# Four edits to an eight-core retention and attention kernel: turns by chunk, a smaller first load, one product for two tiles, a bias added by the output product

## The chip, the cores and the metric

The kernel runs on the 8 cores of one Trainium2 chip. Every core works on its own 4 of 32 sequences, and no core talks to another. The metric is the device time of one launch in microseconds, that of the slowest core; the table below gives the median of several runs.

## What is computed

The first half of the reference is a two-layer retention network, applied to X of 32 sequences of 256 tokens with 128 features. Its result is added to X and normalised, and a second block (attention with 32 heads of 4 features, then an expert network of one expert for each core) follows. The part that the change touches is this:

```python
Q = _apply_xpos(jnp.einsum('bld,hde->bhle', X, Wq), sc, sin, cos, False)
K = _apply_xpos(jnp.einsum('bld,hde->bhle', X, Wk), sc, sin, cos, True)
...
Yn = (Y - mu) * jax.lax.rsqrt(var + EPS)
Yn = Yn * gn_w.reshape(HEADS, 1, HV)[None] + gn_b.reshape(HEADS, 1, HV)[None]
Yc = jnp.transpose(Yn, (0, 2, 1, 3)).reshape(b, l, VD)
G = X @ W_G
gate = G * jax.nn.sigmoid(G)
return gate * Yc @ W_O
...
for i in range(LAYERS):
    Y = _msr(_layernorm(X, ln1_w[i], ln1_b[i]), ...) + X
    h = _layernorm(Y, ln2_w[i], ln2_b[i])
    h = jax.nn.gelu(h @ ffn_w1[i] + ffn_b1[i], approximate=False)
    X = h @ ffn_w2[i] + ffn_b2[i] + Y
```

## The kernel before

A core's 4 sequences are two units (u = 0 and 1) of 512 tokens, each four chunks of 128 tokens. A retention pass of one unit through one layer is 42 numbered steps; two units times two layers make four passes. Each engine has its own program, and all five are written from one list of pieces, `order()`: the steps of unit 1 in order, and the table `BEHIND` says how many steps of unit 0 stand before each of them. Inside an engine the order is as written; between engines there are only semaphores. The attention that follows runs in 36 slots over 32 tiles, with TensorE (PE), VectorE (DVE) and ScalarE (ACT) in a fixed interleaving.

The steps of a pass that matter here, in order:

- Normalise (`normalise`, L190): DVE writes `xh` in four instructions, one for each chunk, after GpSimd (POOL) has made the inverse root (L184). The semaphore is raised after the fourth.
- Turn (`turn`, L488): PE transposes the four chunks into one PSUM bank; ACT copies the bank to `hT` (L794 in the first norm, L827 in the second) with scale and bias.
- K and Q (L506): four products of 512 columns. DVE rotates them (L1048, L1049, L1052) and makes `q_own` (L1070).
- V and gate (L493, L513): ACT takes the tanh, DVE makes `gate` (L1074).
- Scores (L456) in pairs, each masked by DVE into `prob` (L1084; its eight tiles are `scratch`, `rot_a`, `rot_b`, `xh` and `resb`), then the products with V (L467), and the cross term (L477) that completes y in a PSUM bank.
- Group norm: ACT squares y (L818) and copies it to SBUF (L820); PE sums (L545); ACT takes the root; DVE inverts it (L1090) and spreads it (L1092); PE transposes that (L551); DVE makes z in two instructions, spread times gain times y (L1098), then plus bias times gate (L1101).
- Output: PE multiplies z by W_O (also L493, `project`), DVE adds the input (L1105), and the second norm, its turn, and the feed-forward products (L564 and L571) follow.

While the two units are in their scores, POOL fills the operands of the later attention with constants (`set_ones(l)`, once for each layer): `q_rows` (L945), `k_rows` (L946) and `v_ones` (L947, L949). It starts when ACT and DVE have written `q_own` of unit 1 (`even_done`, `odd_done`).

The weights come in four packs by DMA from the SP queue, in the order x of unit 0, first, x of unit 1, second, third, fourth. The first holds the identity, the norm columns and the weights of Q and K of both layers. DVE's first instruction that reads it is the cast `ident_bf`, which stands ahead of the first `normalise`:

```python
if tuple(at) == (0, 0, NORM_1):
    dve.wait_ge(loaded[0], 16)
    nc.vector.tensor_copy(ident_bf[:], ident)
```

In the attention, once for every two slots, `turn_max` builds `q_less` in a bank: two products of 256 columns bring two query tiles in (L602), four of 128 columns add the maxima (L607).

Of the kernel before, what the change touches and what calls it, by code (L numbers as in the profile page):

```python
# [15 lines left out]
P = 128  # L16
D = 128
# [118 lines left out]
FIRST = [("ident", (P,)), ("ln", (4, LAYERS)), ("wqk", (4, LAYERS, P))]  # L136
SECOND = [("xpos", (4, L)), ("mask", (P,)), ("own", (2,)), ("block", (P,)), ("mean", (RH,)), ("wv", (LAYERS, D)),
# [49 lines left out]
def normalise(nc, dve, src, dst, mv, rstd, rstd_done, n, done, chunks=NC):  # L187
# [4 lines left out]
    last.then_inc(done, 1)  # L192


def build(nc, out, x, packs):
    with ExitStack() as ctx:
# [79 lines left out]
        squares, y, zT = rot_a, rot_b, hT  # L276
        roots = rot_a
        y_gained = xh
# [6 lines left out]
        def each(name, shape):  # L285
# [21 lines left out]
        y_mm, squared, y_done, var_mm, g_sd, g_root, roots_done, spread_mm, y_scaled, z_done = sems(  # L307
            "y_mm squared y_done var_mm g_sd g_root roots_done spread_mm y_scaled z_done")
# [138 lines left out]
        def _(pe):  # L447
# [49 lines left out]
            def retention(u, l, s):  # L497
                n = pass_no(u, l)
                if s == TURN_1:
                    pe.wait_ge(n1_done, n)  # L500
                    turn(B(u, 0), lambda c: xh[u][:, c], n1_turn)
                for i in range(2):
                    if s == PROJECT[i]:
                        pe.wait_ge(n1_hT, n)
                        for j, b in enumerate((K_BANK, Q_BANK)[i]):
                            m = nc.tensor.matmul(B(u, b)[:], w["wqk"][:, 2 * i + j, l], hT[u][:], start=True, stop=True)  # L506
# [46 lines left out]
                if s == O:  # L553
                    if l == 0:
                        pe.wait_ge(loaded[2], 16)
                    pe.wait_ge(z_done, n)
                    project(B(u, 0), zT[u], w["wo"][:, l], o_mm)
                if s == TURN_2:
                    pe.wait_ge(n2_done, n)
                    turn(B(u, 1), lambda c: xh[u][:, c], n2_turn)  # L560
# [15 lines left out]
            def prepare(u, what):  # L576
                if what == "turn":
                    pe.wait_ge(xh_done, u + 1)
                    turn(TURN_BANK[u], lambda c: xh[u][:, c], x_turn)
# [9 lines left out]
            def turn_max(g):  # L589
# [716 lines left out]
```

## Time and profile before

| | us |
|---|---|
| median of 3 runs | 279.72 (279.56 to 279.82) |
| the profiled execution | 279.27 |
| its longest core, first to last instruction (core 5) | 277.5 |
| its shortest core (core 4) | 272.5 |
| PE busy in core 5 | 241.8 (87%) |
| DVE busy in core 5 | 182.5 (66%) |
| ACT busy in core 5 | 134.6 (49%) |
| POOL busy in core 5 | 72.9 (26%) |

What lies around the longest core's span is 279.27 - 277.5 = 1.8 us. Retention takes about the first 140 us, attention with its experts the rest. A row of the timeline gives the start, the length, the engine and line, the operation with output and inputs, and in brackets how long the engine was idle before it and what ended that. A busy PE is modelled and is not PE at its peak.

### The profile page before, as it was taken

The numbers are of one execution on the slowest core, as the hardware profiler recorded it, in microseconds if no ns is written. First come the engines' busy times: TensorE is split into PE (matmuls) and PEld (weight loads), VectorE is DVE, ScalarE is ACT, GpSimd is POOL, SyncE is SP. The second block draws the span as 40 slices with busy tenths as digits, with TensorE's granted clock in tenths as the row PEclk, the third lists the DMA queues.
The fourth block names the chain that finished last, engine by engine and source line by source line (L and its number), as shares of the span: only waits on it lengthen the run. The fifth ranks groups of instructions, "written<-read, shape, count | busy, mean of one in ns | idle before, by whom it ended". The sixth has DMA issues, their size and how long they took to land.

```text
span 277.5 us, 5350 instructions; the slowest of 8 cores (272.5 to 277.5 us)
## 1 busy us (share of the span) xinstructions
PE 241.8 (87%) x2100; PEld 136.1 (49%) x2100; DVE 182.5 (66%) x399; ACT 134.6 (49%) x246; POOL 72.9 (26%) x124
## 2 busy tenths in 40 slices
PE   0699797878989899599998998999999999999990
PEld 0357566463745677366654343443433444432690
DVE  1678856454197753845255889999899899910235
ACT  2133031513243030443724157997899699776820
POOL 6103923031011940332560311221113111110003
PEclk9999997795999975779999999999999999999998
DMA  6940000000000000000053331000000000000002
GB/s 142 289 177 1 2 2 0 0 2 0 0 1 0 2 2 0 1 1 2 0 143 87 103 96 31 0 4 2 2 0 4 2 2 0 2 2 0 0 2 76
DMA packets 5160, 8.22 MB, mean 30 GB/s; under 512 B 912, under 2 KB 4240, under 8 KB 5008
## 3 DMA queue, kind: packets, MB, share of 16 engines
q1 hardware_dynamic: 4736, 7.56, 9.6%
q10 hardware_dynamic: 400, 0.33, 0.5%
q8 instruction: 17, 0.28, 0.5%
q14 instruction: 7, 0.06, 0.1%
HBM read 4.21 MB, written 0.52 MB: 17 GB/s over the span
## 4 chain that ended last, share of the span: by engine, by line
PE 71%; DVE 16%; ACT 3%; issue 3%; POOL 3%; DMA 2%; POOLq 0%; DVEq 0%; SPq 0%; ACTq 0%
PE bank L662 11%; PE bank L644 11%; PE bank L506 6%; PE bank L484 5%; PE bank L456 4%; PE bank L493 4%; PE bank L564 4%; DVE xh L190 4%; PE bank L571 3%; PE bank L704 3%; PE bank L626 3%; PE bank L488 3%; PE bank L467 3%; DMA pack<-first 2%; PE bank L602 2%
## 5 line engine op out<-in xcount | busy, mean ns | idle before, releaser
L1131 DVE TENSOR_REDUCE mx<-bank 128x2 f32<-128x512 f32 x128 | 81.4, 685 | 7.9 <-PE bank L626 7.0
L875 ACT ACTIVATE prob_a<-bank 128x512 f32<-128x512 f32 x128 | 71.5, 597 | 18.7 <-PE bank L644 15.8
L626 PE MATMUL bank<-k_rows,q_rows 32*128 32x256 bf16 x256 | 42.3, 272 | 0.3 <-issue 0.3
L662 PE MATMUL bank<-prob_a,v_ones 128*32 128x256 f32 x512 | 40.7, 391 | 0.5 <-ACT prob_a L875 0.5
L644 PE MATMUL bank<-q_less,k_rows 32*128 32x256 bf16 x256 | 39.8, 271 | 0.9 <-DVE mx L1131 0.9
L644 PEld LDWEIGHTS bank<-q_less,k_rows 32*128 32x128 bf16 x256 | 12.5, 92 | 36.2 <-ACT prob_a L875 20.2
L987 POOL CAST m_part<-mx 128x16 bf16<-128x16 f32 x16 | 4.0, 253 | 69.4 <-DVE mx L1131 69.4
L818 ACT ACTIVATE rot_a<-bank 128x512 f32<-128x512 f32 x4 | 2.4, 597 | 37.1 <-PE bank L477 37.1
L488 PE MATMUL bank<-pack,xh 128*128 128x128 f32 x40 | 7.7, 325 | 13.9 <-DVE xh L190 13.7
L564 PE MATMUL bank<-hT,pack 128*128 128x512 f32 x32 | 18.7, 739 | 0.9 <-ACT hT L827 0.9
L506 PE MATMUL bank<-hT,pack 128*128 128x512 f32 x32 | 17.4, 684 | 1.6 <-ACT hT L794 1.6
L456 PE MATMUL bank<-q_own,k_rot 32*128 32x256 f32 x128 | 17.0, 422 | 1.7 <-DVE scratch L1084 1.1
L626 PEld LDWEIGHTS bank<-k_rows,q_rows 32*128 32x128 bf16 x256 | 14.7, 92 | 6.4 <-DVE mx L1131 4.0
L182 POOL TENSOR_TENSOR var<-mv,eps 128x4 f32<-128x4 f32 x10 | 2.0, 200 | 59.1 <-DVE mv L175 59.1
L832 ACT ACTIVATE scratch<-bank,pack 128x512 f32<-128x512 f32 x16 | 11.0, 687 | 12.9 <-PE bank L564 12.8
L662 PEld LDWEIGHTS bank<-prob_a,v_ones 128*32 128x32 f32 x512 | 10.2, 108 | 14.2 <-issue 9.3
L571 PE MATMUL bank<-pack,scratch 128*128 128x128 f32 x128 | 16.0, 277 | 0.2
L571 PEld LDWEIGHTS bank<-pack,scratch 128*128 128x128 f32 x128 | 15.2, 192 | 1.6 <-issue 1.0
L190 DVE TENSOR_SCALAR xh<-res,mv,rstd 128x128 f32<-128x128 f32 x24 | 11.4, 534 | 6.0 <-POOL rstd L184 6.0
L493 PEld LDWEIGHTS bank<-pack,hT 128*128 128x128 f32 x80 | 12.2, 226 | 5.5 <-issue 3.7
L484 PE MATMUL bank<-zeros 128*128 128x512 f32 x28 | 14.9, 630 | 0.0
L493 PE MATMUL bank<-pack,hT 128*128 128x128 f32 x80 | 13.3, 320 | 1.1 <-DVE hT L1101 1.1
(130 smaller groups left out, 406.1 us busy)
## 6 DMA issues: line engine op xcount, KB each, us to landing
q_rows<-part_a SPq DMA_DIRECT2D x24, 64.0 KB, 2.0
pack<-third SPq DMA_DIRECT2D x1, 1286.0 KB, 13.8
k_rows<-part_a SPq DMA_DIRECT2D x19, 64.0 KB, 2.0
pack<-second SPq DMA_DIRECT2D x1, 901.0 KB, 10.6
pack<-fourth SPq DMA_DIRECT2D x1, 835.0 KB, 15.3
pack<-first SPq DMA_DIRECT2D x1, 580.0 KB, 5.9
x<-x SPq DMA_DIRECT2D x2, 256.0 KB, 5.3
k_rows<-part_a ACTq DMA_DIRECT2D x5, 64.0 KB, 2.1
```

Source lines behind the costliest of these rows:

```text
L190: last = nc.vector.tensor_scalar(dst[:, c], src[:, c], mv[:, c, 0:1], rstd[:, c:c + 1], ALU.subtract, ALU.mult)
L456: m = nc.tensor.matmul(out, k_rot[u][rows_of(g), t0:t0 + P], q_own[u][rows_of(g), s, :, c * P:(c + 1) * P], start=True, stop=True)
L484: nc.tensor.matmul(unread[:], zeros[:, 0:P], zeros[:], start=True, stop=True)
L493: t = nc.tensor.matmul(chunk(dst, c), chunk(src, c), weights, start=True, stop=True)
L506: m = nc.tensor.matmul(B(u, b)[:], w["wqk"][:, 2 * i + j, l], hT[u][:], start=True, stop=True)
L564: nc.tensor.matmul(B(u, F_BANK[f])[:], w["w1"][:, l, f * P:(f + 1) * P], hT[u][:], start=True, stop=True).then_inc(f1_mm, 1)
L571: t = nc.tensor.matmul(chunk(B(u, 2), c), chunk(hidden[u][:, f], c), w["w2"][:, l, f], start=(f == 0), stop=(f == NF - 1))
L626: m = nc.tensor.matmul(A_BANK[(a * QUADS + j) % 3][:, i * L:(i + 1) * L], q_rows[u][rows_of(j), t, q0:q0 + P], k_rows[u][rows_of(j), t, s ...
L644: m = nc.tensor.matmul(B_BANK[place["exp", T, f] % RING][:, i * L:(i + 1) * L], k_rows[u][rows_of(j), t, k0:k0 + P], q_less[T // MT % 2][r ...
L662: m = nc.tensor.matmul(PV_BANK[rows_of(j), a * L:(a + 1) * L], v_tile(u, 2 * s + k, t, j), prob_a[T % 2][:, j, k], start=(t == 0 and k == ...
L875: nc.scalar.activation(prob_a[T % 2][:, b_head(f)].rearrange("p k q -> p (k q)"), B_BANK[place["exp", T, f] % RING][:], ACT.Exp, scale=AE ...
L1131: nc.vector.tensor_reduce(mx[a // TILES][:, :, a % TILES, j], A_BANK[(a * QUADS + j) % 3][:].rearrange("p (q k) -> p q k", q=2), AX.X, ALU.max
```

## The change

Four edits, and one that goes with the second.

1. `normalise` raises its semaphore after each chunk (`by_chunk=True`) in all norms that feed a turn, and `turn` waits for each chunk before its transpose.
2. The first pack holds the Q and K weights of layer 0 only (`wqk0`), 128x648 instead of 128x1160 floats; those of layer 1 (`wqk1`) go to the head of the second, which grows by the same 512 columns. The cast `ident_bf` moves from after NORM_1 to after ROTATE[1] of unit 0, where DVE waits for the third pack.
3. `turn_max` brings its two query tiles in with one product of 512 columns.
4. The group norm's bias: `z = gate * (norm + bias)` is split. DVE makes `bias_gated` = gate times bias (into `hT`) right behind `gate`, and `y_gated` = y times gate from the PSUM bank in place of ACT's copy; z becomes one instruction, spread times gain times `y_gated` (into `xh`). PE adds four products of `bias_gated` with W_O ahead of the four of z, into the same bank. The wait of the first scores is for `bias_ready`.

```diff
-FIRST = [("ident", (P,)), ("ln", (4, LAYERS)), ("wqk", (4, LAYERS, P))]
-SECOND = [("xpos", (4, L)), ("mask", (P,)), ("own", (2,)), ("block", (P,)), ("mean", (RH,)), ("wv", (LAYERS, D)),
+FIRST = [("ident", (P,)), ("ln", (4, LAYERS)), ("wqk0", (4, P))]
+SECOND = [("wqk1", (4, P)), ("xpos", (4, L)), ("mask", (P,)), ("own", (2,)), ("block", (P,)), ("mean", (RH,)), ("wv", (LAYERS, D)),
...
     for c in range(chunks):
         last = nc.vector.tensor_scalar(dst[:, c], src[:, c], mv[:, c, 0:1], rstd[:, c:c + 1],
                                        ALU.subtract, ALU.mult)
-    last.then_inc(done, 1)
+        if by_chunk:
+            last.then_inc(done, 1)
+    if not by_chunk:
+        last.then_inc(done, 1)
...
-            def turn(dst, src, done, chunks=NC):
+            def turn(dst, src, done, chunks=NC, made=None, n=0):
                 for c in range(chunks):
+                    if made is not None:
+                        pe.wait_ge(made, (n - 1) * chunks + c + 1)
                     t = nc.tensor.transpose(chunk(dst, c), src(c), ident)
...
                 if s == PAIR_0:
                     pe.wait_ge(rotated[1], n)
-                    pe.wait_ge(gate_done, n)
+                    pe.wait_ge(bias_ready, n)
...
                 if s == O:
...
+                    for c in range(NC):
+                        nc.tensor.matmul(chunk(B(u, 0), c), chunk(bias_gated[u], c), w["wo"][:, l], start=(c == 0),
+                                         stop=False, skip_group_check=True)
                     pe.wait_ge(z_done, n)
-                    project(B(u, 0), zT[u], w["wo"][:, l], o_mm)
+                    for c in range(NC):
+                        t = nc.tensor.matmul(chunk(B(u, 0), c), chunk(zT[u], c), w["wo"][:, l], start=False, stop=True,
+                                             skip_group_check=True)
+                    t.then_inc(o_mm, 1)
...
-                for k in range(MT):
-                    nc.tensor.matmul(bank_of[:, k * L:(k + 1) * L], ident_bf[:],
-                                     q_rows[u][:, t0 + k, s * L:(s + 1) * L], start=(k == 0), stop=False,
-                                     skip_group_check=True)
+                nc.tensor.matmul(bank_of[:].rearrange("p (k q) -> p k q", k=MT), ident_bf[:],
+                                 q_rows[u][:, t0:t0 + MT, s * L:(s + 1) * L], start=True, stop=False,
+                                 skip_group_check=True)
...
-                if s == KEEP_Y:
-                    nc.scalar.activation(y[u][:], B(u, Y_BANK)[:], ACT.Copy).then_inc(y_done, 1)
...
                     nc.vector.scalar_tensor_tensor(gate[u][:], gate_t[u][:], 1.0, B(u, 3)[:], ALU.add, ALU.mult
                                                    ).then_inc(gate_done, 1)
+                    dve.wait_ge(gate_done, n)
+                    nc.vector.tensor_scalar(bias_gated[u][:], gate[u][:], w["gn"][:, 1, l:l + 1], None, ALU.mult
+                                            ).then_inc(bias_ready, 1)
...
+                if s == KEEP_Y:
+                    dve.wait_ge(squared, n)
+                    nc.vector.tensor_tensor(y_gated[u][:], B(u, Y_BANK)[:], gate[u][:], ALU.mult).then_inc(y_done, 1)
...
-                    nc.vector.scalar_tensor_tensor(flat(y_gained[u]), B(u, 3)[:], w["gn"][:, 0, l:l + 1], y[u][:],
-                                                   ALU.mult, ALU.mult).then_inc(y_scaled, 1)
-                    dve.wait_ge(y_scaled, n)
-                    nc.vector.scalar_tensor_tensor(zT[u][:], flat(y_gained[u]), w["gn"][:, 1, l:l + 1], gate[u][:],
-                                                   ALU.add, ALU.mult).then_inc(z_done, 1)
+                    nc.vector.scalar_tensor_tensor(zT[u], B(u, 3)[:], w["gn"][:, 0, l:l + 1], y_gated[u][:],
+                                                   ALU.mult, ALU.mult).then_inc(z_done, 1)
```

The programs' rows below have the line of the kernel they are from; the same instruction has another line in the changed kernel (L1074 is L1079, L1084 is L1092, L493 of the output is L561 and L565), and `x4` means four in a row. A number behind a tile's name is its unit or bank.

DVE, layer 0, from `q_own` of unit 1 to its and unit 0's first masks, before:

```order
L1070 TENSOR_SCALAR q_own1<-q_rot1,pack1 128x2x256
L1074 SCALAR_TENSOR_TENSOR gate1<-gate_t1,bank7 128x512
L1084 TENSOR_TENSOR scratch0<-bank0,pack1 128x512
L1084 TENSOR_TENSOR scratch0<-bank2,pack1 128x512
L1078 TENSOR_TENSOR state0<-bank1,pack1 128x256
```

The same place in the changed kernel:

```order
L1075 TENSOR_SCALAR q_own1<-q_rot1,pack1 128x2x256
L1079 SCALAR_TENSOR_TENSOR gate1<-gate_t1,bank7 128x512
L1082 TENSOR_SCALAR hT1<-gate1,pack2 128x512
L1092 TENSOR_TENSOR scratch0<-bank0,pack1 128x512
L1092 TENSOR_TENSOR scratch0<-bank2,pack1 128x512
L1086 TENSOR_TENSOR state0<-bank1,pack1 128x256
```

`bias_gated` of unit 1 (in `hT1`) stands between the gate and the masks of unit 0.

DVE, layer 0, from the second norm of unit 0 to z of unit 1, before:

```order
L190 TENSOR_SCALAR xh0<-res0,mv0,rstd0 128x128 x4
L1090 RECIPROCAL g_stat1<-g_stat1 128x32
L1092 COPY rot_a1<-g_stat1 128x512
L1098 SCALAR_TENSOR_TENSOR xh1<-bank7,pack2,rot_b1 128x512
L1101 SCALAR_TENSOR_TENSOR hT1<-xh1,pack2,gate1 128x512
L1105 TENSOR_TENSOR res1<-bank4,x11 128x512
```

And changed:

```order
L190 TENSOR_SCALAR xh0<-res0,mv0,rstd0 128x128 x4
L1098 TENSOR_TENSOR rot_b1<-bank5,gate1 128x512
L1101 RECIPROCAL g_stat1<-g_stat1 128x32
L1103 COPY rot_a1<-g_stat1 128x512
L1109 SCALAR_TENSOR_TENSOR xh1<-bank7,pack2,rot_b1 128x512
L1113 TENSOR_TENSOR res1<-bank4,x11 128x512
```

`y_gated` (in `rot_b1`) has come in ahead of the reciprocal, and one of the two instructions of z is gone.

PE, layer 0, from the spread of unit 0's roots to its output product, before:

```order
L551 MATMUL bank3<-pack0,rot_a0 128x128 x4
L456 MATMUL bank4<-q_own1,k_rot1 128x256
L456 MATMUL bank6<-q_own1,k_rot1 128x256
L456 MATMUL bank4<-q_own1,k_rot1 128x256
L456 MATMUL bank6<-q_own1,k_rot1 128x256
L493 MATMUL bank0<-pack2,hT0 128x128 x4
```

And changed:

```order
L555 MATMUL bank3<-pack0,rot_a0 128x128 x4
L459 MATMUL bank4<-q_own1,k_rot1 128x256
L459 MATMUL bank6<-q_own1,k_rot1 128x256
L459 MATMUL bank4<-q_own1,k_rot1 128x256
L459 MATMUL bank6<-q_own1,k_rot1 128x256
L561 MATMUL bank0<-pack2,hT0 128x128 x4
L565 MATMUL bank0<-pack2,xh0 128x128 x4
```

Four products of the bias stand ahead of the four of z.

## Rows read from the trace of the kernel before

**Rows 1.** The page, the chain that ended last in core 5, by engine.

```profile
PE 71%; DVE 16%; ACT 3%; issue 3%; POOL 3%; DMA 2%; POOLq 0%; DVEq 0%; SPq 0%; ACTq 0%
```

**Rows 2.** Timeline of core 5, the start.

```profile
5.99 1.01 POOL L184 TENSOR_TENSOR rstd<-var,minus_half 128x4 f32<-128x4 f32 x1
...
7.14 0.23 DVE L1204 CAST ident_bf<-pack 128x128 bf16<-128x128 f32 x1 [1.58 <-DMA pack<-first]
7.28 1.11 DVE L190 TENSOR_SCALAR xh<-x,mv,rstd 128x128 f32<-128x128 f32 x4
...
8.54 1.08 PE L488 MATMUL bank<-pack,xh 128*128 128x128 f32 x4 [8.54 <-DVE xh L190]
...
12.74 0.42 DVE L1196 TENSOR_REDUCE v_mean<-pack 128x16 f32<-128x256 f32 x1
```

**Rows 3.** Timeline of core 5, layer 0, around the gate of unit 1.

```profile
24.74 0.49 DVE L1070 TENSOR_SCALAR q_own<-q_rot,pack 128x512 f32<-128x512 f32 x1
...
25.14 0.68 DVE L1074 SCALAR_TENSOR_TENSOR gate<-gate_t,bank 128x512 f32<-128x512 f32 x1
...
25.60 3.51 POOL L945 MEMSET q_rows<- 128x4096 bf16 x1 [13.95 <-ACT q_own L811]
...
26.45 1.29 DVE L1084 TENSOR_TENSOR scratch<-bank,pack 128x512 f32<-128x512 f32 x2 [0.63 <-PE bank L456]
...
28.55 2.48 DVE L1084 TENSOR_TENSOR scratch<-bank,pack 128x512 f32<-128x512 f32 x4 [0.48 <-PE bank L456]
```

**Rows 4.** Timeline of core 5, layer 1, around the gate of unit 1.

```profile
89.30 3.51 POOL L945 MEMSET q_rows<- 128x4096 bf16 x1 [10.88 <-ACT q_own L811]
...
90.30 0.68 DVE L1074 SCALAR_TENSOR_TENSOR gate<-gate_t,bank 128x512 f32<-128x512 f32 x1
```

**Rows 5.** Timeline of core 5, layer 0, second norm of unit 0 under POOL's addition.

```profile
47.61 1.26 POOL L957 TENSOR_TENSOR resb<-res,pack 128x512 f32<-128x512 f32 x1
47.67 2.05 DVE L190 TENSOR_SCALAR xh<-res,mv,rstd 128x128 f32<-128x128 f32 x4 [1.40 <-POOL rstd L184]
```

**Rows 6.** Timeline of core 5, layer 0, z and output product of unit 0.

```profile
41.52 0.75 DVE L1101 SCALAR_TENSOR_TENSOR hT<-xh,pack,gate 128x512 f32<-128x512 f32 x1
...
42.42 1.69 PE L493 MATMUL bank<-pack,hT 128*128 128x128 f32 x8 [0.75 <-DVE hT L1101]
```

**Rows 7.** Timeline of core 5, layer 0, output product of unit 1 and what follows.

```profile
50.69 1.06 PE L551 MATMUL bank<-pack,rot_a 128*128 128x128 f32 x4
...
55.92 1.05 PE L493 MATMUL bank<-pack,hT 128*128 128x128 f32 x8
...
57.01 0.69 DVE L1105 TENSOR_TENSOR res<-bank,x 128x512 f32<-128x512 f32 x1 [3.62 <-PE bank L493]
...
62.65 0.66 PE L488 MATMUL bank<-pack,xh 128*128 128x128 f32 x4 [2.10 <-DVE xh L190]
```

**Rows 8.** Timeline of core 5, layer 1, output product of unit 0.

```profile
108.89 2.08 PE L493 MATMUL bank<-pack,hT 128*128 128x128 f32 x8
```

**Rows 9.** Timeline of core 3, the same output product.

```profile
104.59 1.16 PE L493 MATMUL bank<-pack,hT 128*128 128x128 f32 x8 [0.37 <-DVE hT L1101]
```

**Rows 10.** Timeline of core 5, layer 1, output of unit 1, turn of unit 1.

```profile
118.33 2.08 PE L493 MATMUL bank<-pack,hT 128*128 128x128 f32 x8 [0.33 <-DVE hT L1101]
...
127.06 0.66 PE L488 MATMUL bank<-pack,xh 128*128 128x128 f32 x4 [0.54 <-DVE xh L190]
```

**Rows 11.** Timeline of core 5, attention, the two products and what follows.

```profile
199.38 0.39 PE L602 MATMUL bank<-q_rows,ident_bf 128*128 128x256 bf16 x2
199.61 0.39 PE L607 MATMUL bank<-ident_bf,m_part 128*128 128x128 bf16 x4
```

**Rows 12.** All cores: span, and mean granted clock of TensorE.

```profile
core 3: 272.6 us, clock 0.963
...
core 5: 277.5 us, clock 0.940
```

**Rows 13.** Core 5 by windows: PE, PEld, DVE, ACT, POOL busy, PEclk, DMA, GB/s.

```profile
101.00:111.00 10.00, 9.67 (x90) 6.84 (x89) 4.67 (x8) 0.08 (x1) 0.00 (x0) 0.50 0.01 2
```

More of the change, by code:

```diff
@@ L275, in build @@
         hidden = [t[:, 0:NF * UNIT].rearrange("p (f t) -> p f t", t=UNIT) for t in scratch]
-        squares, y, zT = rot_a, rot_b, hT
+        squares, y_gated, bias_gated = rot_a, rot_b, hT
+        zT = [t[:].rearrange("p c d -> p (c d)") for t in xh]
         roots = rot_a
-        y_gained = xh
         prob_a = two("prob_a", [P, QUADS, 2, L])
@@ L499, in retention @@
                 if s == TURN_1:
-                    pe.wait_ge(n1_done, n)
-                    turn(B(u, 0), lambda c: xh[u][:, c], n1_turn)
+                    turn(B(u, 0), lambda c: xh[u][:, c], n1_turn, made=n1_done, n=n)
                 for i in range(2):
@@ L505, in retention @@
                         for j, b in enumerate((K_BANK, Q_BANK)[i]):
-                            m = nc.tensor.matmul(B(u, b)[:], w["wqk"][:, 2 * i + j, l], hT[u][:], start=True, stop=True)
+                            m = nc.tensor.matmul(B(u, b)[:], w[f"wqk{l}"][:, 2 * i + j], hT[u][:], start=True, stop=True)
                         m.then_inc(kq_mm[i], 1)
@@ L555, in retention @@
                         pe.wait_ge(loaded[2], 16)
+                    for c in range(NC):
+                        nc.tensor.matmul(chunk(B(u, 0), c), chunk(bias_gated[u], c), w["wo"][:, l], start=(c == 0),
+                                         stop=False, skip_group_check=True)
                     pe.wait_ge(z_done, n)
-                    project(B(u, 0), zT[u], w["wo"][:, l], o_mm)
+                    for c in range(NC):
+                        t = nc.tensor.matmul(chunk(B(u, 0), c), chunk(zT[u], c), w["wo"][:, l], start=False, stop=True,
+                                             skip_group_check=True)
+                    t.then_inc(o_mm, 1)
                 if s == TURN_2:
-                    pe.wait_ge(n2_done, n)
-                    turn(B(u, 1), lambda c: xh[u][:, c], n2_turn)
+                    turn(B(u, 1), lambda c: xh[u][:, c], n2_turn, made=n2_done, n=n)
                 if s == F1:
@@ L577, in prepare @@
                 if what == "turn":
-                    pe.wait_ge(xh_done, u + 1)
-                    turn(TURN_BANK[u], lambda c: xh[u][:, c], x_turn)
+                    turn(TURN_BANK[u], lambda c: xh[u][:, c], x_turn, made=xh_done, n=u + 1)
                 if what == "project":
@@ L1108, in retention @@
                 if s == APPLY_2:
[L1109 removed]
+                    normalise(nc, dve, res[u], xh[u], mv[u], rstd[u], n_root[u], norm_no(l, 1), n2_done,
+                              by_chunk=True)
                 if s == F2[-1]:
@@ L1280 @@
         "ln": columns(a["ln1_w"], a["ln1_b"], a["ln2_w"], a["ln2_b"]),
-        "wqk": np.stack(with_partner(a["Wk"]) + with_partner(a["Wq"]), axis=1),
+        **{f"wqk{l}": np.stack([t[:, l] for t in with_partner(a["Wk"]) + with_partner(a["Wq"])], axis=1)
+           for l in range(LAYERS)},
         "own": own, "block": block, "mean": mean,
```

14 lines of the change are left out of this document (6 added, 8 removed).

## Prediction

> **What bounds the kernel now.** I read the chain of waits first. Seven tenths of it are TensorE and most of the rest is VectorE [rows 1]: in retention the two hand work back and forth, and in attention PE is full. ACT and POOL hardly stand on it, so moving work off ACT is worth little by itself, and putting work onto DVE or PE costs where they are the ones waited for. Then I compared the cores. They run the same program on like data, yet core 5 takes 277.5 us and core 3 takes 272.6 [rows 12]. The reported time is that of the slowest core, and what makes it slow stands in the windows: from 101 to 111 us core 5 had a granted clock of 0.50, the 1.2 GHz level [rows 13], and its output product took 2.08 us where that of core 3 took 1.16 [rows 8, 9]. So each added PE instruction must be priced at either level. Last I read the timeline at each place that the change touches.
>
> My sum is made against the profiled execution, 279.27 us. The median of the runs is 279.72, 0.45 above; the sum of the changes is put on the median.
>
> **The smaller first pack, and the first turn.** Before, DVE waits until 7.14 for the first pack, casts, and starts `xh` at 7.28; but the inverse root that `xh` needs is only ready at 5.99 + 1.01 = 7.00 [rows 2]. The load alone is thus worth 0.28 us. The turn by chunk adds more: `xh` takes 1.11, the turn started 0.15 behind its end and took 1.08 for four transposes, 0.27 each at the low clock of the start [rows 2]. Now three of them lie beside DVE and one remains, so 3 x 0.27 = 0.81 goes. Together 1.1 us. DVE must still treat the V weights (0.42 us at 12.74, and a second instruction like it), which come in the second pack, and no byte of x or of the first two packs together is saved: that pack lands no earlier. DVE was at those weights at 12.74 right behind its other work, so its later rows can follow the earlier products only in part. I take 0.9; the bounds are 0.3 (the load only) and 1.1. **-0.9.** The cast and the wait that moved with it stand where DVE waited for the third pack anyway; 0.23 us there is covered by DVE's waits for the next products, and would cost 0.23 without them.
>
> **The bias on DVE, under POOL's fills.** This is the largest term. The new instruction multiplies gate by one column, 512 wide, SBUF to SBUF, the form of L1070, which takes 0.49 [rows 3]. For unit 0 it falls into waits of DVE for PE and costs nothing (0.5 without that cover). For unit 1 it does not. POOL starts its fill of `q_rows` at 25.60, released by `q_own`, and is at it for 3.51 us, to 29.11; DVE's gate ends at 25.82, so the bias multiplication would be issued just inside the fill [rows 3]. The trace has no DVE operation of this kind under a fill. The nearest row is `xh` under POOL's addition: the four `tensor_scalar`s, SBUF to SBUF as well, took 2.05 us instead of 1.11, and the addition was running from 47.61 to 48.87 [rows 2, 5]. The excess of 0.94, with the 0.06 by which DVE started later than POOL and the first one's own work, says that the first stood until POOL's instruction was over. Bounds: nothing (a fill does not hold DVE), or until the end of the fill. I take the second, since the row is the same form on DVE and a plain POOL instruction. Behind it in DVE's queue stand the masks of unit 0, which PE's next scores need. They started at 26.45; they would start at about 29.25, 2.8 later. DVE then had a wait of 0.48 for scores that themselves need the first mask [rows 3], so little of it is cover: **+2.7**. In layer 1 the fill runs from 89.30 to 92.81 and the gate ends at 90.98 [rows 4]; the bias is through at about 93.0, 2.1 behind the gate. Queued behind are state and two masks, and PE's scores: **+2.1**.
>
> The Trainium skill, page "SBUF — State Buffer", section "Who interferes with whom", says that a DVE instruction in a two-port mode (it names `tensor_scalar`) and any GpSimd instruction take one shared port pair as an exclusive lock for the whole instruction, and that whoever comes second fully blocks. [rows 5] agree for an addition that reads SBUF; no row shows it for a fill that only writes. By that rule the sum is what I take, 4.8; with no lock it would be 0.
>
> **The output product and z.** Each pass loses one DVE instruction of 0.75 from z [rows 6], and gains four products of 128 columns in front of z's, which are as many as L493 has: 1.05 us at the high clock, 2.08 at the low one [rows 7, 8]. They are free only while PE stands idle before z. `y_gated`, 0.69 like a mask from PSUM, moves from ACT to DVE ahead of the reciprocal of the roots. By pass:
>
> - Layer 0, unit 0: PE waited 0.75 for z [rows 6]. z comes 0.75 earlier, less what `y_gated` delays the reciprocal, at most 0.7; but in the 0.75 PE now has the bias to do. That takes 1.05 at the high clock, 1.69 as the product took here: 0.3 to 0.9 later. If the fuller wait kept the clock high, the product itself would gain 0.6, so the lower bound is -0.3. **+0.3.**
> - Layer 0, unit 1: here PE did not wait for z. L551 (50.69) waits for the roots, stands before the feed-forward products of unit 0, and DVE now makes `y_gated` first, right behind `xh`: 0.6 later. Then the output product at 55.92 is 1.0 longer, less the overlap of its ends, 0.9; and DVE's residual at 57.01 waited for exactly it, 3.62 us idle [rows 7]. **+1.5**, bounds 0.9 and 1.7.
> - Layer 1, unit 0: PE waited 0.37 for z in core 3, and not at all in core 5 [rows 8, 9]. The bias costs 0.4 in the first case and 2.0 in the second. `y_gated` is covered by a wait of DVE for scores. I take the middle, **+1.2**.
> - Layer 1, unit 1: the product waited 0.33 for z at the low clock [rows 10]. With the turn before it ending 0.8 earlier, PE can start the bias then, but 2.0 of bias against 1.1 of room: **+0.8**, bounds 0 and 1.7.
>
> **The other turns by chunk.** Ten turns, but it counts only where PE waits for `xh` and its successor waits for the turn. That is so at 62.65 (idle 2.10) and 127.06 (idle 0.54), where 0.66 for four becomes 0.16 for one [rows 7, 10]: 0.5 each. The one behind [rows 5] is swallowed by L551, counted above; at the others PE came late anyway. With 0.1 for the turn that opens attention, **-1.1**; bounds -0.5 and -2.
>
> **One product for two tiles.** The pair starts at 199.38 and the maxima's products at 199.61: 0.23 for 512 columns [rows 11]. One product streams the same columns; what goes is one weight load and one start. 16 times, PE full there. From 0 to 16 x 0.1; I take **-0.2**, as 0.23 leaves hardly anything over the streaming.
>
> **Sum:** -0.9 + 2.7 + 2.1 + 0.3 + 1.5 + 1.2 + 0.8 - 1.1 - 0.2 = +6.4. On the median: 279.72 + 6.4 = **286.1 us**.
>
> **Rivals.**
>
> *No lock by a fill.* The 4.8 becomes about 0.4, the bias's own 0.49 in layer 1, where DVE has no wait in front of the masks. The sum is 6.4 - 4.8 + 0.4 = +2.0: 281.7. Against it speak [rows 5], for it only that a fill reads nothing.
>
> *The low clock leaves the slow core, without a lock.* This one ends faster. Core 5 is 277.5 - 272.6 = 4.9 us behind core 3, and 101 to 111 is the longest stretch in which its clock was low [rows 12, 13]; I take 3 to 4.9 for it. The bias products fill PE's waits before z; if that, and the shifted times, keep every core at the high clock there, 3.9 goes and the third pass costs 0.4 instead of 1.2: 281.7 - 3.9 - 0.8 = 277.0. It decides whether even one of eight cores falls to the low clock ahead of 101 us, since the slowest counts; that makes it the less likely. It needs DVE not to be held, or PE gets idle exactly there.
>
> *The same with the lock:* 286.1 - 3.9 - 0.8 = 281.4. Against it: the lock adds PE waits of 2 to 3 us at about 27 and 92 us, and more low clock behind them is as likely. A stretch of 3 us at the low level, with PE's share doubled, costs up to 1.5 us (as 2.08 against 1.16 does in a small one, [rows 8, 9]), two of them 3: that is the upper end.
>
> **How the numbers follow.** Forecast with the lock: 0.62, 283.5 to 289.5 by the bounds of the passes and the clock. Lock with the low clock gone: 0.08, 280.5 to 282.5. No lock: 0.14, 280 to 283.5. Faster: 0.16, 275.5 to 279. The range 279.0 to 289.5 leaves out the faster case and what lies above the forecast's own range, together just under 0.2. A measurement here can tell 0.2%, 0.56 us, from no change. Faster by more than that: 0.16; within: 0.04, from the low end of "no lock"; slower: 0.80.
>
> **What would show it.** The lock: a `tensor_scalar` of gate, of about 3.5 us in layer 0 and 2 us in layer 1 in unit 1, ending with the fill, and of 0.49 in unit 0; masks of unit 0 late by as much. The output: eight passes of the bias in front of z's, with PE busy and not waiting at layer 0's second and layer 1's passes; the residuals late. The start: `xh` at about 7.0, K's product at about 9.5 instead of 10.55. Turns: one transpose behind the last chunk. I am wrong if the bias multiplication under the fill takes 0.5 us, or if the slowest core has no low stretch near 101.

## The result, and the profile after

| | before | after |
|---|---|---|
| median of 5 runs, us | 279.74 (279.56 to 281.74) | 302.51 (300.33 to 312.56) |
| ratio, 95% interval | | 1.0733 [1.0652, 1.0815] |
| the profiled execution, us | 279.27 | 302.51 |
| its slowest core | core 5, 277.5 | core 3, 300.3 |

The change makes the kernel 22.8 us slower; the forecast was 6.4 us slower, 286.1, and the range ended at 289.5. Executions of every kernel here, the one before among them, now and then run at a granted clock of 0.81 in some cores for most of the span, on one chip all of them; core spans below leave these disturbed cores out, and times such executions, except where it is said, and so does the ratio above, by which the change costs 20.5 us. "Median core" means the median span of all undisturbed cores of a kernel's runs; that of the kernel before was 275.5 to 276.5 in each group of runs.

The page of the changed kernel, its slowest core, with TensorE's granted clock in 40 slices:

```profile
span 300.3 us, 5380 instructions; the slowest of 8 cores (285.5 to 300.3 us)
...
PE 261.1 (87%) x2116; PEld 148.4 (49%) x2116; DVE 191.6 (64%) x403; ACT 132.8 (44%) x242; POOL 73.4 (24%) x124
...
PEclk9997555879599955567999999999999999999997
...
PE 72%; DVE 18%; ACT 3%; POOL 3%; issue 2%; DMA 1%; POOLq 0%; DVEq 0%; ACTq 0%
```

The shares of the chain are those of [rows 1] within two points, which tells nothing: PE is 19.3 us busier than in core 5 before (241.8), though the products added are 16 of 128 columns. The row of the clock says where that comes from: slices of 7.5 us with a 5, from 30 to 52 us, at 75 to 82 us and from 105 to 127 us.

All cores of the same execution (span, mean granted clock):

```profile
core 1: 288.9 us, clock 0.926
...
core 3: 300.3 us, clock 0.880
core 4: 291.3 us, clock 0.900
core 5: 285.5 us, clock 0.933
```

Even the fastest core lost 13.0 us (272.5 before, 285.5 now); cores that run the same program on like data differ by 14.8, before by 5.0.

**Layer 0.** The timeline of core 3, where [rows 3] stood before:

```profile
23.71 3.51 POOL L950 MEMSET q_rows<- 128x4096 bf16 x1 [13.56 <-ACT q_own L818]
24.00 3.49 DVE L1082 TENSOR_SCALAR hT<-gate,pack 128x512 f32<-128x512 f32 x1
...
27.15 3.79 POOL L951 MEMSET k_rows<- 128x4096 bf16 x1
27.42 1.27 DVE L1092 TENSOR_TENSOR scratch<-bank,pack 128x512 f32<-128x512 f32 x2
...
28.14 2.31 PE L459 MATMUL bank<-q_own,k_rot 32*128 32x256 f32 x16 [2.58 <-DVE scratch L1092]
```

The bias multiplication was issued 0.29 behind the fill and lasted until 27.49, 0.27 behind its end (27.22), not 0.49. The masks behind it came late, and PE waited 2.58 us for them. That much was forecast. What follows wasn't: the row of score products (x16, as each float32 product leaves two records in the trace) now takes 2.31 us, and 1.37 in a core at the high clock (shown below). Core 3 by windows, 22 to 42 and 42 to 55 us, before (columns: length; PE, PEld, DVE, ACT and POOL busy with instructions; PEclk; DMA share; GB/s):

```profile
22.00:42.00 20.00, 16.78 (x204) 12.43 (x203) 15.17 (x26) 4.89 (x10) 11.15 (x4) 1.00 0.01 2
42.00:55.00 13.00, 10.09 (x60) 6.10 (x60) 6.20 (x18) 5.18 (x9) 2.43 (x3) 0.74 0.00 0
```

and in the changed kernel:

```profile
22.00:42.00 20.00, 16.88 (x137) 12.04 (x138) 13.60 (x19) 2.07 (x6) 11.43 (x4) 0.62 0.01 1
42.00:55.00 13.00, 13.00 (x108) 10.24 (x106) 5.52 (x10) 2.08 (x4) 0.00 (x0) 0.53 0.01 1
```

PE is as busy as before, 16.88 us of 20 against 16.78, but leaves 137 records where there were 204. By windows of 1 us every core of this execution falls to 0.50, the level of 1.2 GHz, between 26 and 29 us, and stays there to about 42 us in four cores and to 53 to 55 us in the other four.

**Layer 1.** Core 3, where [rows 4] stood:

```profile
100.73 3.51 POOL L950 MEMSET q_rows<- 128x4096 bf16 x1 [10.88 <-ACT q_own L818]
...
102.44 5.53 DVE L1082 TENSOR_SCALAR hT<-gate,pack 128x512 f32<-128x512 f32 x1
104.17 3.51 POOL L951 MEMSET k_rows<- 128x4096 bf16 x1
107.63 4.00 POOL L952 MEMSET v_ones<- 128x4352 f32 x1
...
108.94 1.65 PE L459 MATMUL bank<-q_own,k_rot 32*128 32x256 f32 x6 [5.51 <-DVE scratch L1092]
```

DVE should have been let go at 104.24 with `q_rows`; it wasn't before 107.97, with `k_rows`. POOL's next fill got in ahead of it. In this execution that happened in cores 1, 3 and 6 (5.53 us each); the other five have 2.08. Behind PE's wait of 5.51 us the clock of core 3 is at 0.50 again, for 27 us:

```profile
105.00:133.00 28.00, 22.39 (x196) 15.67 (x197) 14.40 (x21) 2.37 (x4) 7.15 (x3) 0.51 0.00 1
```

Behind the same wait it was there for only 10 us in cores 1 and 6.

**The start.** Core 3, where [rows 2] stood:

```profile
5.30 1.01 POOL L184 TENSOR_TENSOR rstd<-var,minus_half 128x4 f32<-128x4 f32 x1
6.35 1.11 DVE L190 TENSOR_SCALAR xh<-x,mv,rstd 128x128 f32<-128x128 f32 x4 [1.48 <-POOL rstd L184]
...
6.84 1.15 PE L493 MATMUL bank<-pack,xh 128*128 128x128 f32 x4 [6.84 <-DVE xh L190]
```

`xh` is started by the inverse root, not by the pack, and the turn ends 0.53 behind it, where it ended 1.23 behind before.

**Stage by stage.** The rows of the timelines give seven stages: A to the start of unit 1's `q_own` in layer 0, B to the end of unit 0's residual, C to that of unit 1's; D, E, F the same in layer 1; G the rest. The forecast's terms are sorted into them.

| stage | forecast | before, core 5 | after, core 3 | difference |
|---|---|---|---|---|
| A | -0.9 | 24.7 | 22.9 | -1.8 |
| B | +2.7 +0.3 | 20.1 | 32.0 | +11.9 |
| C | +1.5 | 12.9 | 14.5 | +1.6 |
| D | -0.5 | 30.7 | 30.4 | -0.3 |
| E | +2.1 +1.2 | 23.3 | 35.5 | +12.2 |
| F | +0.8 | 9.4 | 9.1 | -0.3 |
| G | -0.8 | 156.3 | 155.9 | -0.4 |

Of 22.8 us, 24.1 lie in the two stages with the bias multiplication under a fill. Forecast there were 6.3. The other stages together give 1.3 back.

### The profile page after: what moved, and what is told of

Same layout as the page of the kernel before. It is cut to its first block, busy times and chain, and to the rows that moved or that the text cites. A ratio compares the mean times of both kernels' runs of the same rounds, so it can differ in the third digit from the quotient of the medians.

```text
span 300.3 us, 5380 instructions; the slowest of 8 cores (285.5 to 300.3 us)
## 1 busy us (share of the span) xinstructions
PE 261.1 (87%) x2116; PEld 148.4 (49%) x2116; DVE 191.6 (64%) x403; ACT 132.8 (44%) x242; POOL 73.4 (24%) x124
## 4 chain that ended last, share of the span: by engine, by line
PE 72%; DVE 18%; ACT 3%; POOL 3%; issue 2%; DMA 1%; POOLq 0%; DVEq 0%; ACTq 0%
PE bank L669 10%; PE bank L651 10%; PE bank L459 8%; PE bank L573 5%; PE bank L487 5%; PE bank L470 4%; PE bank L510 4%; DVE hT L1082 3%; DVE xh L190 3%; PE bank L711 2%; PE bank L493 2%; PE bank L580 2%; PE bank L633 2%; PE bank L561 2%; POOL rstd L184 2%
## 5 line engine op out<-in xcount | busy, mean ns | idle before, releaser
L459 PE MATMUL bank<-q_own,k_rot 32*128 32x256 f32 x128 | 26.1, 616 | 9.0 <-DVE scratch L1092 9.0
L651 PEld LDWEIGHTS bank<-q_less,k_rows 32*128 32x128 bf16 x256 | 12.5, 92 | 36.2 <-ACT prob_a L880 20.2
L459 PEld LDWEIGHTS bank<-q_own,k_rot 32*128 32x128 f32 x128 | 15.7, 295 | 15.2 <-DVE scratch L1092 10.3
L493 PE MATMUL bank<-pack,xh 128*128 128x128 f32 x40 | 8.8, 323 | 10.7 <-DVE xh L190 10.7
L669 PEld LDWEIGHTS bank<-prob_a,v_ones 128*32 128x32 f32 x512 | 10.2, 108 | 14.2 <-issue 9.3
L1092 DVE TENSOR_TENSOR scratch<-bank,pack 128x512 f32<-128x512 f32 x16 | 10.2, 682 | 5.5 <-PE bank L459 5.5
## 6 DMA issues: line engine op xcount, KB each, us to landing
pack<-fourth SPq DMA_DIRECT2D x1, 835.0 KB, 14.8
```

The costliest lines, as they stand in the source:

```text
L459: m = nc.tensor.matmul(out, k_rot[u][rows_of(g), t0:t0 + P], q_own[u][rows_of(g), s, :, c * P:(c + 1) * P], start=True, stop=True)
L651: m = nc.tensor.matmul(B_BANK[place["exp", T, f] % RING][:, i * L:(i + 1) * L], k_rows[u][rows_of(j), t, k0:k0 + P], q_less[T // MT % 2][r ...
L669: m = nc.tensor.matmul(PV_BANK[rows_of(j), a * L:(a + 1) * L], v_tile(u, 2 * s + k, t, j), prob_a[T % 2][:, j, k], start=(t == 0 and k == ...
```

## The experiments

**The theories.** *Hold and clock*: the fill holds DVE, PE waits, and the clock that falls behind the wait costs more than the wait. *Hold alone*: the hold costs all of it by itself, whatever the clock does. *Output*: the four bias products that each pass has more, and `y_gated`, cost it, and the fills nothing.

### The whole change again, and without its bias edit

The changed kernel once more:

> The changed kernel itself, on the chip of the three runs beside it, so that they can be compared core by core. Cores that are not disturbed should span 285 to 300 us, as in its first profile.

299.6 to 304.0 us, median core 290.1, before on the same chip 275.4.

The first three edits without the fourth (twice before, and once more in the last group):

> The changed kernel with the fourth edit undone: turns by chunk, smaller first pack and one product for two tiles remain, the bias is as before. By my sum these are -0.9 - 1.1 - 0.2 = -2.2 of the kernel before, and the turns of the output passes 0.6 more where L551 no longer follows late: 277 to 278. The rival, that shifted times alone bring the low clock on, says 282 or more.

> The changed kernel without its fourth edit, beside the kernel before. Its undisturbed cores spanned 273.3 to 277.0 us. Theory: the three edits are worth 1.5 to 2.5 us on a core, so the spans are 270.5 to 275.5 and the time about 277.5. Rival: the clock takes back what they give (on the other chip their slowest undisturbed cores, 277.0, had a mean clock of 0.931), and the time is that of before.

Median cores 275.6 and 275.1, against 276.4 and 275.5 before beside them; one time without a disturbed core, 281.0. So the whole loss is the fourth edit's.

### The fills wait for the bias

The fourth edit whole; POOL starts its fills when unit 1's bias multiplication is done, so neither can hold the other:

```diff
                             pool.wait_ge(odd_done, pass_no(1, l))
+                            pool.wait_ge(bias_ready, pass_no(1, l))
                             set_ones(l)
```

> The changed kernel, with one more wait on POOL: the fills of the later attention start only when DVE's bias multiplication of unit 1 is done. Nothing else moves. Theory (the shared port, then the clock): the 3.5 and 5.5 us of that instruction fall to 0.49, PE's idle gap of 2.6 us behind it goes, and with it the low clock from 27 us on; 280 to 283 us, as my rival without a lock had it (281.7). Rival (the added products on PE and the work moved to DVE are the loss): little changes, 295 or more.

> The changed kernel with the fills behind the bias multiplication, once more beside the changed kernel. Its undisturbed cores spanned 274.6 to 282.7 us, about 278 in the middle, on another chip; the same here, and 8 us or more below the changed kernel's.

Median cores 278.2 and 278.1, times from 281.72; ratio to before 1.008 [1.0008, 1.0151]. Its timeline, core 1, layer 0:

```profile
23.66 0.49 DVE L1083 TENSOR_SCALAR hT<-gate,pack 128x512 f32<-128x512 f32 x1
24.29 3.51 POOL L950 MEMSET q_rows<- 128x4096 bf16 x1 [13.99 <-DVE hT L1083]
```

The fill that stood 0.34 ahead of the bias or less now starts 0.63 behind it. On the chip that ran both, that takes the median core from 290.1 to 278.1, 12.0 us, and the median time from 302.2 to 284.3, 17.9 us: the slowest of eight cores gains more than the middle one. *Output* falls. What is left of the fourth edit is 278.1 - 275.1 = 3.0 us in the median core.

### The instruction alone, in the kernel before

Nothing of the change but an unread `tensor_scalar` of gate in its place:

```diff
+                    dve.wait_ge(gate_done, n)
+                    nc.vector.tensor_scalar(hT[u][:], gate[u][:], w["gn"][:, 1, l:l + 1], None, ALU.mult)
```

> The kernel before with one instruction more in each pass, and nothing else: DVE multiplies gate by the bias column into hT behind the gate, and nobody reads it. Theory (the port pair, then the clock): in unit 1 it lasts until POOL's fill ends, PE idles 2.6 us, the clock falls behind 27 us, and a core spans 284 to 297 us where it spanned 272.5 to 277.5. Rival (the loss is in the four products added to each output, and y taken from ACT to DVE): 273 to 279.

Two times, 301.0 and 301.6 us, median core 291.5: one instruction of 0.49 us four times makes the kernel before as slow as the whole change.

### Two inputs in place of one

The same multiplication as `tensor_tensor` with the column spread, fills as in the change:

> The changed kernel, with the bias multiplication written as a tensor_tensor of two SBUF inputs (gate, and the bias column repeated) instead of a tensor_scalar of one. POOL is left alone. If what holds DVE is the port pair taken in a two-port mode, this form takes 0.7 us under a fill that only writes, and the time is that of the kernel with the fills behind the bias, within 1 us: 280 to 283. If any DVE instruction from SBUF to SBUF is held by a fill, 300 as before.

The timeline of its core 0, layer 0:

```profile
25.16 3.51 POOL L950 MEMSET q_rows<- 128x4096 bf16 x1 [14.01 <-ACT q_own L818]
25.49 0.69 DVE L1082 TENSOR_TENSOR hT<-gate,pack 128x512 f32<-128x512 f32 x1
...
26.84 1.37 PE L459 MATMUL bank<-q_own,k_rot 32*128 32x256 f32 x16
```

Issued inside the fill, it isn't held, 0.69 each time, and PE doesn't wait. Median core 278.6, as with the fills put behind (278.2 on this chip, where no execution was without a disturbed core). The Trainium skill, page "SBUF — State Buffer", section "Who interferes with whom", tells these two apart: a `tensor_scalar` in a two-port mode contends with any GpSimd instruction, one with two SBUF inputs only with a GpSimd instruction that reads SBUF. By that rule, the trace agrees in both: 3.49 and 0.69 under the same fill.

### One layer at a time

The wait of POOL in one layer only, so that the hold is left in the other:

> The changed kernel with the fills behind the bias multiplication in layer 1 only, so that DVE is held by a fill in layer 0 alone. My sum gave layer 0 a direct price of 2.7 us over the kernel with both fills moved (spans of 278.1 in the middle, 274.7 to 284.8). The theory of the clock: most of the loss hangs on the low clock from 27 us to 42 or 54, so the spans lie 5 to 8 us above, at 283 to 287. Rival (the longer hold of layer 1, 5.5 us, is the main thing): 281.

> The other half: DVE held in layer 1 alone. In the first profile the low clock was there in this stretch with and without the hold (from 100 or 105 us, and from 91 or 103 us with the fills moved), so the clock should cost little more than it does anyway and the direct hold of 2.1 us, or 5.5 where two fills pass, should show: spans of 281 to 283, in the middle. Rival: both layers alike, 284 or more.

Hold in layer 0 only: median core 286.6, times 289.9 and 292.6. That is 8.5 more than 278.1 (from another chip; before beside them differs by 1.0, 276.5 and 275.5), for a hold of 3.45 to 3.50 us in seven of eight cores (6.94 in the eighth, which spans 290.4). Hold in layer 1 only: median core 278.6, but up to 292.3, times 287.6 to 294.5. Its profiled execution has both lengths; core 0, then core 3:

```profile
89.40 2.08 DVE L1084 TENSOR_SCALAR hT<-gate,pack 128x512 f32<-128x512 f32 x1
```

```profile
89.04 3.51 POOL L950 MEMSET q_rows<- 128x4096 bf16 x1 [10.89 <-ACT q_own L818]
90.75 5.53 DVE L1084 TENSOR_SCALAR hT<-gate,pack 128x512 f32<-128x512 f32 x1
92.49 3.51 POOL L951 MEMSET k_rows<- 128x4096 bf16 x1
```

Core 0 spans 279.1, core 3 285.4 (core 7, with 5.53 too, 281.6). The median core hardly feels layer 1; the slowest of eight does.

### PE kept busy behind the hold

Unread products of zeros (512 columns) on PE ahead of unit 0's second score pair, where it stands idle. The hold stays. First in both layers of the whole change, then with the hold in layer 0 alone:

```diff
             def scores(u, l, p):
+                if (u, l, p) == (0, 0, 1):
+                    pe.wait_ge(gate_done, pass_no(1, l))
+                    fill(B(1, 3), 3)
```

> The changed kernel with the stall of DVE left in, but with three unread products of 512 columns of zeros on PE (2.6 us at the high clock) in each layer ahead of the second pair of scores, where PE stood idle for 2.6 us. Theory: the stall itself costs its 2.7 + 2 to 4 us, the rest of the 22.8 us is the clock, so the clock stays at 1.00 behind 27 us and the time is 284 to 290. Rival (the clock falls for another reason, or zeros do not count as work): 300 or more.

> The change with the fills of layer 1 made to wait for unit 1's bias, so that only layer 0's bias is held by a fill, and with three unread 512-column products of zeros on PE ahead of unit 0's second score pair of layer 0, where PE stands idle behind the hold. Without these products the same kernel had a median core of 286.6 us, against 278.1 with no hold at all: 8.5 us. If most of that is the low clock behind PE's wait, the cores in which the clock now stays high through 27 to 42 us span 280.5 to 282, that is the direct hold of 2.5 to 3.5 us and no more, and only cores that still fall stay near 286. If the 8.5 us are the hold itself, all cores stay at 286 or above whatever the clock does.

In both layers the undisturbed cores of the profiled execution part: 278.9 and 282.9 where the clock stayed high behind the hold of layer 0, 283.5 and 284.6 where it fell at 41 us, 291.4 and 304.1 where the hold was 6.94 us and the clock fell at 31. With the hold in layer 0 alone three times are 282.44 to 284.62, the median core 279.9 where it was 286.6 (before beside them: 276.3 and 276.5). So 6.7 of the 8.5 us are the clock's. Core 3 of that kernel:

```profile
24.34 3.51 POOL L953 MEMSET q_rows<- 128x4096 bf16 x1 [14.12 <-ACT q_own L821]
24.64 3.49 DVE L1087 TENSOR_SCALAR hT<-gate,pack 128x512 f32<-128x512 f32 x1
...
26.03 2.79 PE L490 MATMUL bank<-zeros 128*128 128x512 f32 x6
...
28.77 1.37 PE L462 MATMUL bank<-q_own,k_rot 32*128 32x256 f32 x16
```

and by windows, with the row of the kernel without the products (hold in layer 0 only, core 3) below it:

```profile
22.00:42.00 20.00, 17.68 (x198) 12.16 (x196) 16.61 (x25) 4.45 (x9) 11.43 (x4) 1.00 0.01 2
```

```profile
22.00:42.00 20.00, 16.88 (x137) 12.06 (x137) 13.57 (x19) 2.07 (x6) 11.43 (x4) 0.62 0.00 1
```

The same hold of 3.49 us, once at a clock of 1.00 and once at 0.62. In the stages:

| kernel, layer 0 | stage B, us | cores |
|---|---|---|
| no hold | 19.5 to 19.7 | 7 of 8 |
| hold, PE kept busy, clock high | 22.3 | 6 of 8 |
| hold, clock low until about 42 | 26.7 to 26.9 | 4 of 8 (after) |
| hold, clock low until about 54 | 31.6 to 32.0 | 4 of 8 (after) |

The hold itself costs 22.3 - 19.6 = 2.7 us. The clock adds 4.4 to 9.7. *Hold alone* falls. One core of the profiled execution, 4, shows the rest: its multiplication was passed by two fills, three products of zeros didn't reach that far, its clock fell at 34 us, and it spans 289.4 (that execution took 291.61).

```profile
24.65 6.90 DVE L1087 TENSOR_SCALAR hT<-gate,pack 128x512 f32<-128x512 f32 x1
...
32.19 1.15 PE L462 MATMUL bank<-q_own,k_rot 32*128 32x256 f32 x14 [3.44 <-DVE scratch L1097]
```

### The other edits one by one, and the clock

The turns by chunk alone, and the smaller first pack alone:

> The kernel before with the first edit alone. My sum gave the turns 0.8 at the start, which the wait for the pack partly hides, 1.1 later, and 0.6 for the turn behind rows 5: spans 1.5 to 2.5 us under those of before (275.7 in the middle). Rival: low clock in a stretch at about 90 us, which nearly every core of the three edits together has and one of eight of before had, takes it back: 0 to 1 us under.

> The kernel before with the second edit alone. The first pack lands earlier, xh can start when its inverse root is there: 0.3 us by my sum, up to 1 where x lands early as well. Spans 0.3 to 1 us under before. Rival: the shift in time alone brings low clock at about 90 us, and the spans are those of before or above.

Median core 275.9 both, 276.5 before beside them; one time each without a disturbed core, 279.31 and 278.99 us. Each moves next to nothing.

Why three edits forecast at 2.2 us bring 0.4 to 1.3 in the median core (the three groups of runs) showed in their windows. Core 2, 99 to 107 us, before, then with the three edits:

```profile
99.00:107.00 8.00, 6.92 (x101) 4.98 (x101) 5.96 (x10) 2.69 (x5) 2.09 (x2) 1.00 0.01 2
```

```profile
99.00:107.00 8.00, 7.67 (x85) 5.19 (x83) 4.78 (x9) 0.53 (x3) 0.00 (x0) 0.57 0.01 2
```

Stage E is 19.8 us at the high clock and 23.3 or more with a low stretch in it. Before, 2 of 8 cores have the stretch, with the three edits 7 and 5 of 8. To take it away I put unread products ahead of the turns behind the second norm (one and two in layer 0, one in layer 1), with and without the edits. One takes 0.9 us (2.79 for three, above), not the 0.22 of the expectation, and there are four, not six:

```diff
                 if s == TURN_2:
+                    fill(B(u, 1), ((1, 2), (1, 0))[l][u])
```

> The first three edits without the bias edit, once more, on the same chip as the two kernels with the unread products. The median core is expected 0 to 1 us under that of before, with stretches of low clock at 88 to 92 and 98 to 108 us in most cores, as it had on its first chips; if these stretches are absent here, its median core should be about 2 us under before.

> The first three edits without the bias edit, and unread 512-column products of zeros on PE ahead of the turns behind the second norm: 1 and 2 of them in layer 0 (units 0 and 1), 1 and 0 in layer 1, where PE stands idle. If the low clock at 47 to 54, 64 to 70 and 88 to 111 us is what takes the three edits' gain back, these stretches shrink and the median core comes 1 to 3 us under that of the three edits alone. If the clock doesn't answer to what PE does there, or the products stand in the way where PE had no time to spare, the median core is the same or up to 1.3 us above (six products of 0.22 us).

> The kernel before with the same unread products ahead of the turns behind the second norm. It tells what they are worth without the three edits: if the clock takes the edits' gain, this one gains less than the three edits gain from them, and the difference between the two is then near the 2.2 us that were forecast for the three edits (start 0.9, turns 1.1, one product 0.2). If the edits' steps themselves were sized too high, the two differ by under 1 us here too.

Where the clock is undisturbed it works: before with the products has a median core of 271.8 (42 cores) instead of 275.9 (130 cores on the same two chips), and its one time without a disturbed core is 275.61. But such executions became rare. A second chip:

> The first three edits with the unread products ahead of the second turns, on another chip. On the first chip all its cores ran at a granted clock of 0.81 from 54 to 214 us, in all four executions. If its PE work brings that about, it happens here too, in most of its executions and in fewer of those of before. If it came with that chip, it is as rare here as in before, and the median core without it is then 270 to 272 us: 1 to 2 under before with the unread products.

> The kernel before with the unread products ahead of the second turns, on the same chip. The one execution without the clock of 0.81 took 275.6 us, 4 to 5 under before, and five of six had that clock in at least one die. If the products bring it about, most executions lie at 292 to 297 us again and the gain can't be had; if not, most lie at 275 to 277 us and this kernel beats before.

Some of the cores ran at the clock of 0.81 in all 10 executions of the edits with the products (76 of 80 cores) and in 13 of 14 without the edits, on the same two chips as 6 of 18 of before (14 of 144 cores). Core 6 of the first and core 2 of before, 55 to 214 us:

```profile
55.00:214.00 159.00, 151.56 (x1044) 83.32 (x1042) 101.27 (x218) 66.02 (x117) 41.91 (x64) 0.77 0.07 21
```

```profile
55.00:214.00 159.00, 144.14 (x1250) 79.00 (x1249) 114.84 (x243) 80.41 (x145) 45.97 (x77) 0.96 0.07 21
```

So the products make that clock far more frequent, and with it come 291.4 to 308.1 us, where before has 279.2 to 282.8 without it. They aren't alone in that: the turns by chunk alone had it in 5 of 6 executions and the smaller first pack alone in 4 of 5, before beside them in 1 of 7; the three edits in 4 of 5 on a chip where before had it in 3 of 13. No version here beats the kernel before reliably. Within that clock the three edits are worth 292.5 - 289.6 = 2.9 us (medians of cores) where both have the products, and about 1 (293.3 and 293.9 against 292.5) where neither has; at the undisturbed clock 271.8 - 270.5 = 1.3 (four cores only) and 276.0 - 275.1 = 0.9 (all chips). The edits' steps are real, and a shifted low stretch takes part of them back. How PE's work brings on the clock of 0.81 stays open.

## Why the prediction was wrong

**The step that failed** is the size of *the bias on DVE, under POOL's fills*, +2.7 and +2.1, with its upper end, "A stretch of 3 us at the low level, with PE's share doubled, costs up to 1.5 us". By itself +2.7 was right to a tenth (22.3 - 19.6). But I gave the low clock behind PE's new waits a length of 3 us, without a reason. That is the shortest that the trace before has: in core 5 its stretches at 0.50 last 3.4, 3.4, 6.8, 10.3 ([rows 13]) and 6.8 us between 42 and 122 us. Even the longest of them would have been too short. Measured are 14 to 27 us, and 4.4 to 9.7 us lost in layer 0 alone, in every core. In layer 1 of the slowest core it is another 27 us, which its stage E shows: 35.5 us, where two cores with the same hold and 10 us of low clock have 28.5. The changed kernel once more repeats it: its slowest core, 301.1, has the hold of 5.53, 27 us of low clock behind it and a stage E of 35.5. The two stages make up all of the loss. Why the clock stays low for 10 us behind one such wait and for 27 behind another is open.

**Layer 1**: the hold of 2.08 ended with the fill, as forecast, but stage E is only 0.2 to 0.3 us longer in four of the five cores that have it (25.1 against 24.8 without it). That isn't its price, as the clock differs. Core 4 of the kernel whose fills wait, then core 5 of the change, each in about its stage E:

```profile
87.00:112.00 25.00, 21.69 (x238) 15.70 (x234) 15.12 (x28) 4.04 (x8) 11.15 (x4) 0.80 0.01 2
```

```profile
96.00:121.00 25.00, 20.00 (x234) 14.39 (x232) 16.48 (x27) 3.72 (x7) 11.43 (x4) 0.86 0.01 2
```

With the hold the stage has 6.8 us at 1.2 GHz, without it 10.2: less low clock takes up the delay. At the high clock throughout it takes 20.7 without the hold (core 3 of the kernel whose fills wait) and 24.1 to 24.2 with a hold of 2.08 and the three products of zeros (four cores of the kernel with PE kept busy in both layers), so 3.4 for hold and products together; whether 2.1 was right stays open. Not foreseen is that POOL's second fill can get in first. With 5.53 us of hold the stage takes 28.5 in two cores and 35.5 in the slowest. Three of eight cores had it, and the time is the slowest core's; the forecast was made for one core as if all were alike.

**The start**, -0.9: stage A is 23.1 to 23.7 in the median cores of kernels with the edits, 24.5 before. Right. `xh` started with the inverse root as said, though at 6.35 in core 3 and not at about 7.0; K's product at 8.93 to 9.47 in the eight cores, where 9.5 was forecast. The prediction calls the clock of the start low; the four transposes do take 1.08 there, but the granted clock on record from 8 to 10 us is 1.00, so the trace doesn't show why.

**The output and z by pass**, read in the kernel whose fills wait. Layer 0, unit 0: +0.3 forecast, 0.0 measured (19.6 as before at the high clock). Layer 0, unit 1: +1.5 forecast with an upper bound of 1.7, measured +2.9: stage C has a median of 15.4, and of 12.5 with the three edits alone (14.2 before, 12.9 in core 5, which the forecast was made from). Core 5 of the kernel whose fills wait:

```profile
49.58 1.11 PE L555 MATMUL bank<-pack,rot_a 128*128 128x128 f32 x4 [0.99 <-DVE rot_a L1104]
50.49 6.11 PE L573 MATMUL bank<-hT,pack 128*128 128x512 f32 x8
```

and core 5 with the three edits alone:

```profile
49.25 1.11 PE L555 MATMUL bank<-pack,rot_a 128*128 128x128 f32 x4 [0.39 <-DVE rot_a L1093]
50.16 4.86 PE L567 MATMUL bank<-hT,pack 128*128 128x512 f32 x8
```

`y_gated` makes the spread 0.6 late, as forecast, and the bias products add their 0.9; but the four feed-forward products behind the longer wait take 6.11 instead of 4.86, more of them at the low clock (a stretch of 6.8 us around them instead of 3.4). 0.6 + 1.25 + 0.9 = 2.75. It is the same mistake in small; that the stage differs by only 1.2 from the median before is because most cores had the longer low stretch there already. Layer 1, unit 0: +1.2 forecast; +0.9 at the high clock (20.7 against 19.8), 24.8 against 24.5 at the low one. Layer 1, unit 1: +0.8 forecast, -0.7 to +0.1 measured (8.8 to 9.6 against 9.5): the bias fits into PE's wait.

**The other turns and the one product**, -1.3: read in the same kernel: stage D 29.1 instead of 29.5, stage G 155.9 instead of 156.4, so -0.4 and -0.5 of the -0.5 and -0.8 forecast. The product for two tiles wasn't tried apart.

**The rivals.** *No lock by a fill* was refuted as a mechanism, and as a number it was good: without a hold the kernel is 1.008 times the one before, 2.2 us, where +2.0 was forecast. That is partly luck, as its terms missed in both directions (stage C by 1.4, the last pass by up to 1.5 the other way). *The low clock leaves the slow core* went the other way: it came to every core.

## What to carry to other kernels

A `tensor_scalar` on DVE, SBUF to SBUF, issued under a long POOL instruction can be held to its end, and where POOL has several in a row to the end of the second (constant fills here, and [rows 5] for an addition); put POOL's fills behind it, or write it with two inputs from SBUF when the fill only writes. Price a new wait of PE by what the clock does behind it and not by the wait; the longest stretch of low clock that the trace already has (10 us here) is a lower bound, as 14 to 27 us came. Where eight cores run the same program, price the unlucky core: it sets the time.

## What was unexpected of the hardware

- A wait of PE of 2.58 to 2.73 us was followed by 14 to 27 us at 1.2 GHz in all eight cores; with three products of zeros (2.79 us) in the wait the clock stayed at 1.00 from 22 to 41 us in seven of eight, all whose hold was the short one.
- A held DVE instruction can lose its turn to the next POOL instruction: 2.08 or 5.53 us in layer 1, 3.45 to 3.50 or 6.90 to 6.95 in layer 0 (one or two cores of eight in five profiled executions). The fill that comes behind DVE's is longer by what it waits, 3.79 or 4.00 us.
- Four unread products of 0.9 us each win four microseconds at the undisturbed clock, but 23 of 24 executions with them had a granted clock of 0.81 in some cores, from about 55 to 214 us in most of the profiled ones, against 6 of 18 without them on the same chips.
